# Weight preparation of an attention and tree layer: real-input transform folded over mirrored rows, hi/lo halves straight from PSUM, maxima over partitions by TensorE

### What does this kernel compute?

```python
# x: (2, 4096, 512); Wq, Wk, Wv: (512, 512); W_in: (8*255, 512); W_out: (512, 8*255)
def unit_projection(x):
    f = jnp.fft.fft(x)
    f = f / (jnp.abs(f) + EPS)
    return jnp.fft.ifft(f).real

def attn(x):
    query = unit_projection(x @ Wq.T + bq)
    keys = unit_projection(x @ Wk.T + bk)
    values = unit_projection(x @ Wv.T + bv)
    s = cumsum(bind(keys, values), axis=1)      # bind: product of the spectra
    return unbind(s, query)                     # product with the conjugate spectrum

def ffn(x):                                     # 8 trees of 255 nodes
    logits = x @ W_in.T + b_in
    acts = silu(logits)
    masked = acts * (nodes on the path that the signs of the logits choose)
    return masked @ W_out.T

x = x + attn(layernorm(x))
x = x + ffn(layernorm(x))
```

### What does the change do?

The host hands the rows of Wq, Wk and Wv over in an order (FOLD_ROWS) in which mirrored rows stand in opposite halves. Their sums and their differences, 256 rows each, are formed on VectorE and GpSimd, and the fold multiplies the sums by the cosine columns and the differences by the sine columns, with half the rows of the transform matrix; one row that the mirror leaves over is added by a matmul of one row. The folded tiles go round five PSUM banks, and each one's halves are made from PSUM, 512 columns at a time; the copy in SBUF is gone. The scale of a projection group no longer comes from the peak of the folded weights but from a bound on it: the largest magnitude of each row of the weights and the bias, summed over rows by a matmul with ones. W_in's maximum is taken by VectorE's reduce with absolute value, and carried over partitions by two small matmuls with VectorE's reduce between them; both sit inside the V projection of step -1. W_out is loaded once; its bound is a sum of magnitudes that ScalarE accumulates row block by row block in step -1, and its halves move later, three of the four passes of each engine into step 0. The loop from step 1 on is as before.

```diff
+HALVES = ([D // 4, *range(1, QI + 1)], [0, *(HB - m for m in range(1, QI + 1))],
+          [3 * D // 4, *(D - m for m in range(1, QI + 1))], [HB, *(HB + m for m in range(1, QI + 1))])
+FOLD_ROWS = [e for part in HALVES for e in part]
+EVEN_COLS = HB + 1
...
-        dft_s = ffn_mem[:, 0:2048].rearrange("p (k f) -> p k f", k=KT)
-        wnat_s = ffn_mem[:, 2048:8192].rearrange("p (x k d) -> p x k d", x=3, k=KT)
         wout_s = ffn_mem
-        peek_s = win_mem[:, :]
-        fold_abs = xr.rearrange("p j d -> p (j d)")
-        win_abs = arena[:, 0:4096]
-        wf_s = arena[:, 4096:4096 + 3 * KT * D].rearrange("p (x k f) -> p x k f", x=3, k=KT)
+        wnat_s = win_mem[:, 0:6144].rearrange("p (x k d) -> p x k d", x=3, k=KT)
+        dft_s = win_mem[:, 6144:7168].rearrange("p (k f) -> p k f", k=2)
         win_s = wout_mem[:, :]
+        w_even = arena[:, 0:3072].rearrange("p (x k d) -> p x k d", x=3, k=2)
+        w_odd = arena[:, 3072:6144].rearrange("p (x k d) -> p x k d", x=3, k=2)
+        wout_abs = scan_out[:, 0:D]
...
+            sp.dma_start(flag[:, :], flags).then_inc(flag_in, 16)
+            sp.dma_start(bias_in[:, :, :], b_in_t.rearrange("p (c t) -> p c t", c=2)).then_inc(win_in, 16)
+            for j in range(J):
+                sp.wait_ge(xn1_lo_ready, j + 1)
+                transpose(j, xt, xt_ready)
             sp.dma_start(win_s.rearrange("p (k w) -> p k w", k=KT),
                          w_in_t.rearrange("(k p) w -> p k w", p=P)).then_inc(win_in, 16)
-            sp.dma_start(bias_in[:, :, :], b_in_t.rearrange("p (c t) -> p c t", c=2)).then_inc(win_in, 16)
-            sp.dma_start(path[:, :], path_d).then_inc(const_in, 16)
-            sp.dma_start(flag[:, :], flags).then_inc(const_in, 16)
+            sp.dma_start(ident[:, :], eye).then_inc(win_in, 16)
+            sp.dma_start(wout_s.rearrange("p (m d) -> p m d", d=D), w_out_v).then_inc(wout_in, 16)
             sp.dma_start(keep[:, :], keep_d).then_inc(const_in, 16)
             sp.dma_start(tab_hi[:, :], table_hi).then_inc(const_in, 16)
             sp.dma_start(tab_lo[:, :], table_lo).then_inc(const_in, 16)
             sp.dma_start(tab_sp[:, :], table_sp).then_inc(const_in, 16)
...
+            sp.dma_start(path[:, :], path_d).then_inc(const_in, 16)
...
-                if not ffn:
-                    sp.wait_ge(fw_full, 3 * KT)
-                    sp.wait_ge(fb_full, 1)
-                    sp.dma_start(wout_s.rearrange("p (m d) -> p m d", d=D), w_out_v).then_inc(wout_in, 16)
...
+            def bias_fold():
+                pe.wait_ge(dft_in, 16 * 2)
+                pe.wait_ge(b_pair_ready, 1)
+                for f in range(KT):
+                    pairs = [b_pair[:, k, :, :].rearrange("p s q -> p (s q)") for k in range(2)]
+                    part = dft_s[:, :, f * P:(f + 1) * P]
+                    pe.matmul(bank_a[0][:, 6 * f:6 * f + 6], part[:, 0], pairs[0], start=True, stop=False)
+                    if f == 1:
+                        pe.matmul(bank_a[0][:, 6 * f:6 * f + 3], ones[0:1, :], b_pair[0:1, 1, 1, :], start=False,
+                                  stop=False)
+                    mm = pe.matmul(bank_a[0][:, 6 * f:6 * f + 6], part[:, 1], pairs[1], start=False, stop=True)
+                mm.then_inc(fb_full, 1)
+            def bound_of(q):
+                pe.wait_ge(rows_ready, q + 1)
+                if q == V:
+                    pe.wait_ge(grp_all, Q + 1)
+                pe.matmul(bank_a[2 if q == K else 1][:, 0:2 * KT], ones[:, :], mx[:, q, 0:2 * KT], start=True,
+                          stop=True).then_inc(bound_full, 1)
             def fold(q):
 
-                pe.wait_ge(proj_in[q], 16)
                 for m in range(KT):
                     g = q * KT + m
-                    if g >= 3:
-                        pe.wait_ge(fw_copied, g - 2)
-                    for k in range(KT):
-                        mm = pe.matmul(bank_c[g % 3][:, :], wnat_s[:, q, k, m * P:(m + 1) * P], dft_s[:, k, :],
-                                       start=(k == 0), stop=(k == KT - 1))
-                    mm.then_inc(fw_full, 1)
+                    bank, d = fold_bank[g % FOLD_RING], slice(m * P, (m + 1) * P)
+                    if g >= FOLD_RING:
+                        pe.wait_ge(wf_lo_done, g - FOLD_RING + 1)
+                    if m == 0:
+                        pe.wait_ge(even_ready, q + 1)
+                    pe.matmul(bank[:, 0:EVEN_COLS], w_even[:, q, 0, d], dft_s[:, 0, 0:EVEN_COLS], start=True, stop=False)
+                    if m == 0:
+                        pe.wait_ge(odd_rows_ready[q], 1)
+                    pe.matmul(bank[:, P:2 * P], w_odd[0:1, q, 1, d], ones[0:1, :], start=False, stop=False)
+                    pe.matmul(bank[:, 0:EVEN_COLS], w_even[:, q, 1, d], dft_s[:, 1, 0:EVEN_COLS], start=False, stop=True)
+                    pe.matmul(bank[:, EVEN_COLS:], w_odd[:, q, 0, d], dft_s[:, 0, EVEN_COLS:], start=True, stop=False)
+                    pe.matmul(bank[:, EVEN_COLS:], w_odd[:, q, 1, d], dft_s[:, 1, EVEN_COLS:], start=False,
+                              stop=True).then_inc(fold_full, 1)
+                    if m == 0:
+                        bound_of(q)
+            def peaks_in_row(g):
+                pe.wait_ge(peak_ready, 2 * (g - G_IN) + 1)
+                pe.matmul(bank_a[2][0:1, 0:P], mxp[:, g:g + 1], ident[:, :], start=True, stop=True).then_inc(bound_full, 1)
+            def peak_to_all(g):
+                pe.wait_ge(peak_ready, 2 * (g - G_IN) + 2)
+                pe.matmul(bank_a[2][:, 0:1], ones[0:1, :], top[0:1, g:g + 1], start=True, stop=True).then_inc(bound_full, 1)
...
+            pe.wait_ge(cleared, 1)
+            bias_fold()
             fold(Q)
             fold(K)
             fold(V)
-            pe.wait_ge(fb_copied, 1)
-            pe.wait_ge(fw_copied, 3 * KT)
+            pe.wait_ge(grp_all, V + 1)
...
-                if attn:
-                    project(n, V)
+                    if ffn:
+                        project(n, V)
+                    else:
+                        pe.wait_ge(win_in, 16 * 3)
+                        peaks_in_row(G_IN)
+                        project_part(n, V, 0)
+                        peak_to_all(G_IN)
+                        project_part(n, V, 1)
+                        peaks_in_row(G_OUT)
+                        peak_to_all(G_OUT)
...
-            def fold_copy(g):
-                act.activation(wf_s[:, g // KT, g % KT, :], bank_c[g % 3][:, :], ACT.Copy).then_inc(fw_copied, 1)
             def weight_high(src, dst, g, done):
 
                 act.wait_ge(scaled, g + 1)
                 act.activation(dst, src, ACT.Copy, scale=sc[:, g:g + 1]).then_inc(done, 1)
 
-            def projection_high(q):
-                act.wait_ge(fw_copied, KT * (q + 1))
-                weight_high(wf_s[:, q].rearrange("p k f -> p (k f)"), wf_hi[:, q].rearrange("p k f -> p (k f)"),
-                            q, wf_hi_done)
+            def fold_high(g):
+                q, m = g // KT, g % KT
+                act.wait_ge(fold_full, g + 1)
+                weight_high(fold_bank[g % FOLD_RING][:, :], wf_hi[:, q, m, :], q, wf_hi_done)
...
+            def wout_rows():
+                act.wait_ge(wout_in, 16)
+                for m in range(2 * TREES):
+                    if m:
+                        act.wait_ge(wout_rows_ready, m)
+                    act.activation(wout_abs, wout_s[:, m * D:(m + 1) * D], ACT.Abs,
+                                   accum_out=mx[:, G_OUT, m:m + 1]).then_inc(wout_rows_ready, 1)
             act.wait_ge(cleared, 2)
+            act.activation(root_warm[:, :], ln_eps[:, :], ACT.Sqrt)
             std(0, mv1, rs1, ln1_mv, ln1_std)
-            fold_tile(1)
+            fold_high(0)
             high(0, xn1, ln1_done, xn1_hi_ready)
-            for g in (2, 3, 4):
-                fold_tile(g)
-            fold_tile(5)
-            projection_high(Q)
-            for g, c in ((6, 0), (7, 1), (8, 2), (9, 3)):
-                fold_tile(g)
-                win_magnitude(c)
-            projection_high(K)
-            fold_tile(10)
-            peek_magnitude(0)
-            fold_tile(11)
-            peek_magnitude(1)
-            projection_high(V)
+            for g in range(1, 3 * KT):
+                fold_high(g)
...
+                    if isinstance(i, int) and i == 0:
+                        wout_high(1)
...
                     if not ffn:
                         win_high(0)
+                        win_high(1)
+                    elif isinstance(i, int) and i == 0:
+                        wout_high(2)
...
-                        wout_high(0)
-                        wout_high(1)
+                        wout_rows()
                     act.wait_ge(z_sum, n + 1)
                     act.activation(z_hi[:, 0:2, :], prod[:, 0], ACT.Copy).then_inc(z_hi_ready, 1)
                     act.activation(z_hi[:, 2:4, :], prod[:, 2], ACT.Copy).then_inc(z_hi_ready, 1)
```

(226 more changed lines are left out.)

64 lines of the change are left out of this document (5 added, 59 removed).

### What does the profiler show before the change?

The page is one execution under the profiler, slowest core; times in us unless marked ns, Lnnn a source line. Parts: engine busy times, 40 slices in busy tenths (PEclk is TensorE's granted clock), DMA queues, the critical chain, the costliest instruction groups (busy, mean ns, idle before and its releaser), DMA issues.

```text
span 2106.8 us, 40937 instructions
## 1 busy us (share of the span) xinstructions
PE 2018.3 (96%) x15360; PEld 1483.3 (70%) x15360; DVE 1740.3 (83%) x2830; ACT 1062.3 (50%) x1930; POOL 792.2 (38%) x623
## 2 busy tenths in 40 slices
PE   8429999999999999999999999999999999999988
PEld 4326777777777777777777777777777777777755
DVE  4698888888888888888888898888889888888882
ACT  4444565444455554445555444555454455655442
POOL 0054434344443434344343433433343343334330
PEclk9759999999999999999999999999999999999999
DMA  7211111111111111101111110111111111111100
GB/s 266 100 31 30 41 44 46 50 50 40 30 40 50 40 50 50 47 23 40 50 40 50 50 50 26 34 50 40 50 50 50 30 35 45 40 50 50 40 12 20
DMA packets 165500, 101.39 MB, mean 48 GB/s; under 512 B 137954, under 2 KB 138338, under 8 KB 164962
## 3 DMA queue, kind: packets, MB, share of 16 engines
q1 hardware_dynamic: 165474, 101.05, 17.0%
HBM read 33.91 MB, written 16.78 MB: 24 GB/s over the span
## 4 chain that ended last, share of the span: by engine, by line
PE 91%; DVE 0%; issue 0%; ACT 0%; DMA 0%; POOL 0%; SPq 0%; DVEq 0%; POOLq 0%; ACTq 0%
PE bank_a L399 54%; PE bank_b L455 16%; PE bank_c L455 16%; PE bank_c L399 3%; PE bank_b L439 3%; DMA arena<-xn_pair 0%; DVE st L822 0%; ACT L587 0%; POOL arena L766 0%; SPq L319 0%; ACT arena L587 0%; DVE dec L927 0%; DVE arena L967 0%; DVE arena L975 0%; DVE xn_pair L842 0%
## 5 line engine op out<-in xcount | busy, mean ns | idle before, releaser
L399 PE MATMUL bank_a<-arena,win_mem 128*128 128x256 f16 x6144 | 710.0, 273 | 13.3 <-DMA arena<-xn_pair 13.0
L399 PEld LDWEIGHTS bank_a<-arena,win_mem 128*128 128x128 f16 x6144 | 602.3, 98 | 84.6 <-DMA arena<-xn_pair 13.2
L399 PE MATMUL bank_a<-arena,wf_hi 128*128 128x256 f16 x3072 | 509.8, 274 | 15.5 <-ACT arena L566 9.1
L399 PE MATMUL bank_a<-arena,wf_lo 128*128 128x256 f16 x1536 | 421.1, 274 | 0.0
L587 ACT ACTIVATE arena<-bank_a,bias_in,s_logit 128x256 f32<-128x256 f32 x512 | 258.0, 561 | 210.3 <-DVE dec L927 209.2
L455 PE MATMUL bank_c<-wout_mem,arena 128*128 128x512 f16 x1536 | 342.0, 379 | 0.0
L399 PEld LDWEIGHTS bank_a<-arena,wf_hi 128*128 128x128 f16 x3072 | 300.8, 98 | 52.3 <-ACT arena L566 9.4
L455 PE MATMUL bank_b<-wout_mem,arena 128*128 128x512 f16 x1536 | 336.7, 379 | 0.0
L766 POOL TENSOR_TENSOR arena<-arena 128x512 f32<-128x512 f32 x96 | 125.6, 1309 | 530.9 <-ACT arena L575 511.3
L455 PEld LDWEIGHTS bank_b<-wout_mem,arena 128*128 128x128 f16 x1536 | 150.3, 98 | 181.2
L455 PEld LDWEIGHTS bank_c<-wout_mem,arena 128*128 128x128 f16 x1536 | 150.3, 98 | 167.6
(11 more groups left out here) (113 smaller groups left out, 2759.0 us busy)
## 6 DMA issues: line engine op xcount, KB each, us to landing
arena<-in_x SPq DMA_DIRECT2D x32, 512.0 KB, 3.3
arena<-arena SPq DMA_DIRECT2D x32, 512.0 KB, 2.9
out<-arena SPq DMA_DIRECT2D x64, 256.0 KB, 2.0
wout_mem<-in_w_in_t SPq DMA_DIRECT2D x1, 4096.0 KB, 22.0
win_mem<-in_w_out_t SPq DMA_DIRECT2D x1, 4096.0 KB, 21.8
arena<-in_w_out_t SPq DMA_DIRECT2D x1, 4096.0 KB, 16.0
arena<-xn_pair SPq DMA_TRANSPOSE x128, 3.2
arena<-in_dft SPq DMA_DIRECT2D x1, 1024.0 KB, 4.9
```

The costliest lines, as they stand in the source:

```text
L399: mm = pe.matmul(bank, a, b, start=(n == 0), stop=(n == len(pairs) - 1))
```

### How long did it take before?

| | |
|---|---|
| time, median of 3 runs | 2108.72 us (2108.01 to 2109.4) |
| the profiled execution's own time | 2108.54 us |
| its span | 2106.8 us |
| TensorE matmul busy | 2018.3 us (96%) |
| VectorE busy | 1740.3 us (83%) |
| ScalarE busy | 1062.3 us (50%) |
| GpSimd busy | 792.2 us (38%) |
| granted TensorE clock, mean | 0.981 of full speed |
| DMA | 101.39 MB, mean 48 GB/s |

### Faster or slower?

Faster: a run takes 1.4% less time than it did.

The changed kernel takes 2080.39 us (median of 4 runs, 2077.97 to 2081.37) against 2108.69 us before (2108.01 to 2109.4): 0.9864 of it, 95% interval 0.9847 to 0.9881. The profiled execution's span is 2076.2 us against 2106.8, 30.6 less.

The account below looks back on a forecast made before the run. The prediction took VectorE's path ahead of the loop, for which TensorE waits, as the bound: 2108.7 us less 47 for the earlier restart plus 4 given back in step 0 is 2066 us, between 2052 and 2081 in 8 of 10 cases.

Parts of the forecast that it names:

- What bounds it: Ahead of the loop: TensorE stands still 49.6 us for VectorE's special row; the change shortens VectorE's path, the loop stays alone.
- The main cause of the gain: Head of VectorE's path: shorter fold matmuls; folded tiles' scans, copies, magnitudes and W_out's first load go; reduces come in.
- The fold: Head of the path: matmuls fall from 44.0 us to about 25, 1152 columns a tile instead of 2048; halves done near 37.
- The scale of W_in: Behind the fold: four maxima of 2048 columns, about 2.3 us each, to 46; two small matmuls, to 50, where statistics begin.
- the way in which the kernel was to end slower: VectorE's path: a maximum with absolute value takes 10 us, not 2.3; seven passes add 54, giving 2120 us; slower 0.02.
- From the statistics to the running sum: VectorE ahead of the loop: 28.8 us become 27, with all W_in's lower halves ahead of the sum but less waiting.
- From the running sum to the restart: VectorE ahead of the loop: running sum to special row falls from 19.2 us to about 17, as two lower halves leave.
- Step 0: Gives back 4 us: three ScalarE passes of about 2.0 us and one more on VectorE, 4 us of them in the way.
- the restart: TensorE, ahead of step 0: goes on near 95 us, 47 us earlier, once VectorE's special row is ready.

### Why the prediction had the direction and the path right and was 14 us short: the fold and step 0 were mis-sized

The forecast was 2066 us (2052 to 2081); measured were 2080.4 us, 14 more, inside the range by 0.6 us only: two of the four runs lie above it (2081.3 and 2081.4).

The kernel is faster because TensorE, which ahead of step 0 stands still until VectorE is done, goes on 38.5 us earlier. The largest part of this that the runs separate, 15 us, is GpSimd's maxima over partitions with the time for which it stood still around them; the changed kernel takes these maxima by TensorE. Step 0 then gives back 9.1 us.

- **What bounds it: held.** The forecast had the gain come from VectorE's chain ahead of the loop alone. The loop was left as it was (1918.5 us from step 0's last product to the end, 1919.8 before), and the gain came from TensorE's restart (the inverse transform of step -1, ahead of step 0, after a wait of over 40 us), released by VectorE's chain: at 103.9 us instead of 142.3.
- **The main cause of the gain was put down too narrowly.** The forecast named the shorter fold, scans, copies and W_out's first load. It did not name GpSimd, though VectorE's row for W_out's scale carried 10.27 us of waiting for it. That did not spoil its sum, which was added up from the pieces of the new path. The kernel before with nothing but the maxima over partitions left out took 2092.5 us, where the kernel before took 2107.0 beside it, its restart 15.2 us earlier: the largest of the parts. GpSimd had stood still for 12.0, 5.8 and 7.6 us where it changed between an all-reduce (GpSimd's maximum over partitions) of 0.4 us and element-wise work; without the all-reduces these gaps are gone. The Trainium skill, GPSIMD Engine Reference, section 2.1 Instruction dispatch, says that the first call to a freshly loaded kernel costs an unseen code load of about 6 us. The 5.8 us ahead of the all-reduce agree with that in size, and the two gaps on the way back are longer; what GpSimd does in a gap no run shows. The kernel before with half of the fold alone took 2098.9 us (restart 10.1 us earlier); with both edits 2084.0, and with W_out's first load and its peaks left out too 2074.4, where the kernel before took 2107.8 beside them. The three parts add up: they make 34 of the 40 us by which VectorE's special row, the last that TensorE waited for before, comes earlier in the changed kernel. The other 6 were not taken apart.
- **The fold: this step failed.** It was put at 25 us by its columns, with all halves near 37 us. It ran from 11.3 to 43.8 us, 32.5 us; the last lower half ended at 45.4 us, and the statistics began at 58.8 us instead of 50. A tile took 2.34 us (from 18.90 to 21.24 us), not the 1.93 that 1152 of 2048 columns of 3.43 us make, and 12 of these 0.41 us are 4.9 us. The rest are the first two tiles, which took 4.6 and 2.8 us, the matmuls of the bounds between the tiles, and a wait of 0.76 us for a free bank. One tile in the changed kernel, its matmuls and then its weight loads (start, duration):

```profile
18.90 0.60 PE L419 MATMUL bank_c<-win_mem,arena 128*128 128x257 f32 x2
19.43 0.48 PE L423 MATMUL bank_c<-ones,arena 1*128 1x128 f32 x2
19.84 0.70 PE L424 MATMUL bank_c<-win_mem,arena 128*128 128x257 f32 x2
20.38 0.59 PE L425 MATMUL bank_c<-win_mem,arena 128*128 128x255 f32 x2
20.81 0.59 PE L426 MATMUL bank_c<-win_mem,arena 128*128 128x255 f32 x2
```

```profile
19.43 0.29 PEld L423 LDWEIGHTS bank_c<-ones,arena 1*128 1x128 f32 x2 [0.33 <-issue]
19.84 0.30 PEld L424 LDWEIGHTS bank_c<-win_mem,arena 128*128 128x128 f32 x2
20.16 0.41 PEld L425 LDWEIGHTS bank_c<-win_mem,arena 128*128 128x128 f32 x2
20.60 0.40 PEld L426 LDWEIGHTS bank_c<-win_mem,arena 128*128 128x128 f32 x2
```

From start to start the two matmuls of 255 columns took 0.43 us each, as their columns make it. The one-row matmul (L423), which adds the row without a mirror image, took 0.41 us instead of the 0.21 of its 128 columns, and the two of 257 columns on either side of it 0.53 and 0.54 instead of 0.43: together these are the 0.41 us. The loads of the last two matmuls start 0.2 us ahead of them; those of the one-row matmul and of the one behind it start only with the matmul itself. So the time lies around the one-row matmul, with its loads unhidden; a fold without it was not run, so that this is the cause is read from the rows and not shown apart from the 257 columns. The groups by form of TensorE's weight loads in the changed kernel (busy us, mean ns; idle before):

```profile
L425 PEld LDWEIGHTS bank_c<-win_mem,arena 128*128 128x128 f32 x16 | 3.3, 208 | 0.6
...
L423 PEld LDWEIGHTS bank_c<-ones,arena 1*128 1x128 f32 x16 | 2.5, 198 | 3.1 <-issue 2.5 <-DVE arena L1087 0.7
```

One row costs 198 ns a load where 128 rows cost 208. The Trainium skill, TensorE: Matmul & The Clock Gate, section LDWEIGHTS, says that the time of a load goes by its columns and not by its rows. These rows agree. With 1.1 us of matmuls added to each tile the changed kernel took 2091.1 us, its statistics 11.7 us later: the fold's pace sets its head.

- **The scale of W_in: held.** Four reduces with absolute value took 8.86 us, 2.2 each against 2.3 put down, so the way in which the kernel was to end slower, 10 us a pass, did not come about. The two small matmuls and what surrounds them took 4.5 us against 4.
- **From the statistics to the running sum: too short by 2.** 28.9 us against 27 (28.8 before): VectorE's waits in this stretch fell from 7.5 to 1.2 us, but W_in's lower halves in it grew from 6.6 to 11.6 us, and other passes took longer, one of them 2.7 us instead of 1.0.
- **From the running sum to the restart: right by two errors.** It was 16.2 us against the 17 that were put down for the special row alone. The special row ended after 14.6 us. Behind it TensorE waited 1.6 us more for W_out's bound, which the forecast did not have on the path.
- **Step 0: this step failed.** 4 us were put down for the passes moved into it; it gave back 9.1. The passes were counted, their order was not: ScalarE's last pass over W_out waited behind GpSimd's sum of squares, VectorE's lower half and its first decision waited behind that pass, and TensorE idled 6.35 us. With that one pass moved up and nothing else changed the kernel took 2073.5 us, 0.9840 of the kernel before instead of 0.9864, and its step 0 gave back 2.8 us.

So the restart came 8.5 us later than forecast (38.5 us won, not 47), and step 0 gave back 5.1 more than forecast; the rest of the loop, put down as unchanged, was 1.2 shorter. Together this is 12.4 us, what the profiled execution is off (2078.0 us). The median of the four runs lies 2.4 us above it, and no trace shows where.

### What carries over to other kernels?

Look at the idle time of a lightly loaded engine next to its custom instructions: an all-reduce of 0.4 us stood for gaps of 5.8 to 12.0 us, and taking the all-reduces out gave more (15.2 us) than halving the fold (10.1). Size a matmul by its weight load as well as its columns: one of a single row and 128 columns took 0.41 us here, nearly the 0.43 of 128 rows and 255 columns. And where work is moved into another stage, follow each piece's queue: a pass that waits there holds all that its engine has behind it.

### What did the runs show of the hardware?

GpSimd's gaps appeared at the three changes between the all-reduce and element-wise instructions in step -1 (12.0, 5.8 and 7.6 us; 12.4, 6.0 and 6.8 us in the kernel with half the fold) and are absent without the all-reduce. Why the way back took 12 us the first time and 7 the second stays open: the first gap fell together with W_out's second load (391 GB/s from 76 to 84 us), and that was not tried apart. Nor was VectorE's part in it: in the kernel before it was at work for 10.4 of the 12.0 us and 6.8 of the 7.6, and not at all in the 5.8.

After an idle time of 6.35 us TensorE needed 5.12 us for 24 matmuls that otherwise took 2.62, the lower of its two clock levels (1.2 against 2.4 GHz; the granted clock was 0.57 of full speed on average from 137.5 to 144 us). In the kernel with the pass moved up it idled 2.8 us at that place, and the 24 matmuls after it took 2.62 us.
